# Pixels in slots of 128 rows with the fold divided over three engines, and a new order where the common layer meets the experts

### What is the reference?

```python
t = patches(concat([x] + [shift2d(x, s) for s in shifts]))      # (16, 36, 16*16*5*3)
tn = (t - mu) * rsqrt(var + 1e-5) * ln_weight + ln_bias
h = einsum('bnk,dk->bnd', tn, proj_weight) + proj_bias           # d = 192
h = h + attention(layernorm(h))
y = layernorm(h)
p, routes = max(softmax(y @ Ws + bs)), argmax(...)
out = einsum('tef,efd->ted', gelu(einsum('td,edf->tef', y, W1) + b1), W2) + b2
h = h + where(routes == 0, common, p * out[routes] + (1 - p) * out[0])
```

### What was edited?

The pixels are laid out as six slots of 128 rows of the patch, one of 128 rows around it and one of the other 64. The layer norm's vectors come with the early constants (100 KB) ahead of the pixels. Of the shifts 1 to 4 of the fold, GpSimd multiplies 1 to 3, ScalarE 4, and VectorE only adds. ScalarE squares by halves of the tokens. The projection takes the slots around the patch first, and waits for the last shift later. At the seam, tile 1's transposes go behind `up(0)`, with three filling products ahead of it; VectorE adds tile 0's bias before it copies tile 1, and ScalarE loads the expert biases in another order.

```diff
-            for i in range(4):
-                sp.dma_start(xs[0:ROWS, 2 * i:2 * i + 2], xk[:, 2 * i:2 * i + 2]).then_inc(x_in[i], 16)
-            sp.dma_start(lnw_s[0:ROWS], lnw).then_inc(lnw_in, 16)
-            sp.dma_start(lnb_s[0:ROWS], lnb).then_inc(lnw_in, 16)
+            sp.dma_start(cst[:, 0:EARLY_W], consts[:, 0:EARLY_W]).then_inc(early_in, 16)
+            for i in range(3):
+                sp.dma_start(xs[:, 2 * i:2 * i + 2], xk[:, 2 * i:2 * i + 2]).then_inc(x_in[i], 16)
+            sp.dma_start(xs[:, PS], xk[:, PS]).then_inc(x_in[3], 16)
+            sp.dma_start(xs[0:TOP, PS + 1], xh).then_inc(x_in[4], 16)
             for f in range(SHIFTS):
-                sp.dma_start(pw[0:PIX, f], pk[:, f]).then_inc(pw_in[f], 16)
+                sp.dma_start(pw[:, f], pk[:, f]).then_inc(pw_in[f], 16)
...
-            keep_busy(16, 3)
+            keep_busy(8, 3)
 
-            pe.wait_ge(xc_done, 2)
-            pe.wait_ge(fold, SHIFTS - 1)
+            pe.wait_ge(xc_done, 4)
+            pe.wait_ge(edge_w, 2)
...
-                for s in range(XL):
-                    if s == POOL_SLOTS:
-                        pe.wait_ge(fold_pool, 2 * (SHIFTS - 1))
+                for i, s in enumerate(SLOT_ORDER):
+                    if t == 0 and i in (2, 5):
+                        pe.wait_ge(fold, SHIFTS - 1 if i == 2 else SHIFTS)
...
                 if t == TT - 1:
-                    tile_T(0)
-                    tile_T(1)
                     pe.wait_ge(acc_b, t - 1)
                     b2_terms(t)
+                    tile_T(0)
+                    keep_busy(3, 0)
                     pe.wait_ge(texp_done, 1)
                     pe.wait_ge(w1_in, 32)
                     up(0)
+                    tile_T(1)
...
-            dve.wait_ge(first_w, XL)
-            for f in range(1, SHIFTS):
-                dve.wait_ge(pw_in[f], 16)
-                if f > 1:
-                    dve.wait_ge(fold, f - 1)
-                for s in range(POOL_SLOTS):
-                    c = f * XL + s
-                    ins = nc.vector.scalar_tensor_tensor(
-                        out=weff[0:PIX, s, :], in0=pw[0:PIX, f, s, :], scalar=lnw_s[0:PIX, c:c + 1],
-                        in1=weff[0:PIX, s, :], op0=ALU.mult, op1=ALU.add)
-                ins.then_inc(fold, 1)
+            def add_shift(f, s0, s1):
+
+                nc.vector.tensor_tensor(out=weff[:, s0:s1, :], in0=scaled[:, f - 1, s0:s1, :],
+                                        in1=weff[:, s0:s1, :], op=ALU.add).then_inc(fold, 1)
+            dve.wait_ge(first_w, PS)
+            for f in range(1, SHIFTS - 1):
+                dve.wait_ge(scaled_pool, f)
+                wait(dve, fold, f - 1)
+                add_shift(f, 0, PS)
+            dve.wait_ge(fold, SHIFTS - 2)
+            for s0 in range(0, PS, PS // 2):
+                dve.wait_ge(scaled_act, s0 + PS // 2)
+                add_shift(SHIFTS - 1, s0, s0 + PS // 2)
...
             for t in range(TT):
+                if t == 1:
+                    experts_2 = experts_of(2)
                 if t == TT - 1:
                     xT_out(0)
+                    add_bias(0)
                     xT_out(1)
-                    add_bias(0)
...
+            f = SHIFTS - 1
+            act.wait_ge(pw_in[f], 16)
+            for s in range(PS):
+                nc.scalar.activation(scaled[:, f - 1, s, :], pw[:, f, s, :], ACT.Copy,
+                                     scale=const("lnw")[:, f * PS + s:f * PS + s + 1]).then_inc(scaled_act, 1)
...
-            for f in range(1, SHIFTS):
+            pool.wait_ge(early_in, 16)
+            for f in range(1, SHIFTS - 1):
                 pool.wait_ge(pw_in[f], 16)
...
+                nc.gpsimd.tensor_tensor(out=scaled[:, f - 1], in0=pw[:, f],
+                                        in1=const("lnw")[:, f * PS:(f + 1) * PS].unsqueeze(2)
+                                        .broadcast_to([P, PS, D]), op=ALU.mult).then_inc(scaled_pool, 1)
```

More of the change, by code:

```diff
@@ L18 @@
 DC = D - 128
+PIXELS = C * PATCH * PATCH
+PS = PIXELS // 128
+EDGE = 4 * C * PATCH
 XL = 8
-PIX = C * PATCH * 2
-HALO = 4 * C * PATCH // XL
-ROWS = PIX + HALO
+TOP = EDGE - 128
 SHIFTS = 5
@@ L45 @@
 EPS = 1e-5
-POOL_SLOTS = 6
 PROJ_BANK = (4, 5, 6, 1, 4)
 HN_BANK = (7, 0, 7, 5, 6)
+SLOT_ORDER = (6, 7, 0, 1, 2, 3, 4, 5)
 XN_BANK = (2, 3, 2, 3, 6)
@@ L61, in rows, with depth @@
     return min(P, TOK - t * P)
+def depth(s):
+    return TOP if s == XL - 1 else P
 CONST = {}
 _at = 0
-for _n, _w in (("ident", P), ("upper", P), ("diag", N), ("diag_out", N), ("tri", 64), ("iota", EXP), ("first", EXP),
-               ("steps", 8 * STEPS), ("group", 2 * TILES), ("spare", TT), ("token", TT), ("count", XL)):
+for _n, _w in (("ident", P), ("count", XL), ("lnw", SHIFTS * PS + 2), ("lnb", SHIFTS * PS + 2), ("upper", P), ("diag", N), ("diag_out", N), ("tri", 64), ("iota", EXP), ("first", EXP),
+               ("steps", 8 * STEPS), ("group", 2 * TILES), ("spare", TT), ("token", TT)):
     CONST[_n] = (_at, _at + _w)
@@ L71, with constants @@
 CONST_W = _at
-def constants():
+EARLY_W = CONST["upper"][0]
+def constants(lnw, lnb):
     t = np.zeros((P, CONST_W), np.float32)
@@ L99, in constants, with build @@
     cnt[:, :-1, :] += 1
-    col("count")[:PIX] = cnt.reshape(PIX, XL)
-    col("count")[PIX:ROWS] = 1
+    col("count")[:, :PS] = cnt.reshape(P, PS)
+    col("count")[:, PS:] = 1
+    col("lnw")[:] = lnw
+    col("lnb")[:] = lnb
     return t
-def build(nc, xk, pk, ph, lnw, lnb, pb, wqkv, scale, wout, bout, ws, bs, w1, w1d, w1c, b1, w2, b2, b1c, consts, out):
+def build(nc, xk, xh, pk, ph, ph2, pb, wqkv, scale, wout, bout, ws, bs, w1, w1d, w1c, b1, w2, b2, b1c, consts, out):
     fp32 = mybir.dt.float32
@@ L143, in build @@
         xc = take(XL * TOK, "p (s n) -> p s n", s=XL)
-        pw = take(SHIFTS * XL * D, "p (f s d) -> p f s d", f=SHIFTS, s=XL)
+        pw = take(SHIFTS * PS * D, "p (f s d) -> p f s d", f=SHIFTS, s=PS)
+        pedge = take(2 * D, "p (s d) -> p s d", s=2)
+        scaled = take((SHIFTS - 1) * PS * D, "p (f s d) -> p f s d", f=SHIFTS - 1, s=PS)
         weff = take(XL * D, "p (s d) -> p s d", s=XL)
-        sq = take(XL * TOK, "p (s n) -> p s n", s=XL)
+        sq = xs
         xsum = take(TOK, "p (a n) -> p a n", a=1)
@@ L288, in build @@
         ps = ctx.enter_context(nc.psum_tensor("ps", [P, 8, 512], fp32))
-        x_in = [sem(f"x_in{i}") for i in range(4)]
-        lnw_in, cst_in, count_in, ph_in, wq_in, wo_in, small_in = (sem(f"{n}_in") for n in (
-            "lnw", "cst", "count", "halo_w", "wqkv", "wout", "small"))
+        x_in = [sem(f"x_in{i}") for i in range(5)]
+        cst_in, early_in, ph_in, wq_in, wo_in, small_in = (sem(f"{n}_in") for n in (
+            "cst", "early", "halo_w", "wqkv", "wout", "small"))
         pw_in = [sem(f"pw_in{f}") for f in range(SHIFTS)]
@@ L299, in build @@
             "mean_mm", "centred", "squared", "var_mm", "bias_mm", "bias_ev"))
-        fold, fold_pool, first_w, var_ev, rs_done, proj_mm = (sem(n) for n in (
-            "folded", "folded_pool", "fold_first", "var_ev", "rstd_done", "proj_mm"))
+        fold, scaled_pool, scaled_act, first_w, edge_w, var_ev, rs_done, proj_mm = (sem(n) for n in (
+            "folded", "scaled_by_pool", "scaled_by_act", "fold_first", "edge_weights", "var_ev", "rstd_done",
+            "proj_mm"))
         neg_scale, high_w, low_w, hT_low, last_probs = (sem(n) for n in (
@@ L346, in _ @@
         def _(sp):
[L347 to L352 removed]
+            sp.dma_start(cst[:, 0:EARLY_W], consts[:, 0:EARLY_W]).then_inc(early_in, 16)
[3 more added lines that the diff above has]
+            sp.dma_start(xs[0:TOP, PS + 1], xh).then_inc(x_in[4], 16)
             for f in range(SHIFTS):
[L354 removed]
+                sp.dma_start(pw[:, f], pk[:, f]).then_inc(pw_in[f], 16)
                 if f == 0:
[L356 to L358 removed]
+                    sp.dma_start(pedge[:, 0], ph).then_inc(ph_in, 16)
+                    sp.dma_start(pedge[0:TOP, 1], ph2).then_inc(ph_in, 16)
+            sp.dma_start(cst[:, EARLY_W:], consts[:, EARLY_W:]).then_inc(cst_in, 16)
             sp.dma_start(rowv[0:1, 0:D], pb).then_inc(small_in, 16)
@@ L423, in _, with bias_part @@
             for half_ in range(2):
-                nc.tensor.matmul(ps[0:ROWS, half_, 0:288], ones[0:ROWS, 0:ROWS],
-                                 xsum[0:ROWS, 0, half_ * 288:half_ * 288 + 288], start=True, stop=True)\
+                nc.tensor.matmul(ps[:, half_, 0:288], ones[:, :],
+                                 xsum[:, 0, half_ * 288:half_ * 288 + 288], start=True, stop=True)\
                     .then_inc(mean_mm, 1)
-            pe.wait_ge(lnw_in, 32)
-            pe.wait_ge(ph_in, 16)
+            def bias_part(n, column, rhs, k):
+                o = 32 * (n % 4)
+                return nc.tensor.matmul(ps[o:o + 32, 2, 0:D],
+                                        const("lnb")[0:k, column:column + 1].broadcast_to([k, 32]), rhs,
```

(152 more changed lines are left out.)

19 lines of the change are left out of this document (4 added, 15 removed).

### Where does the old version spend its time?

The page is one execution under the profiler, slowest core; times in us unless marked ns, Lnnn a source line. Parts: engine busy times, 40 slices in busy tenths (PEclk is TensorE's granted clock), DMA queues, the critical chain, the costliest instruction groups (busy, mean ns, idle before and its releaser), DMA issues. The chain is left out here.

```text
span 209.2 us, 5016 instructions
## 1 busy us (share of the span) xinstructions
PE 175.4 (84%) x1803; PEld 136.4 (65%) x1803; DVE 141.7 (68%) x567; ACT 79.1 (38%) x142; POOL 64.1 (31%) x74
## 2 busy tenths in 40 slices
PE   0009994998899989988999988999959699999990
PEld 0005784897699958778788877997823255555580
DVE  2568996746676999999999867673233646666430
ACT  0007825200465534565346362566501222223320
POOL 3000850042100265566754312027000223333351
PEclk9999999799999999999999999999987999999997
DMA  5999996000699800000003910004493155531111
GB/s 131 247 238 252 284 408 255 3 2 0 194 483 419 368 12 3 3 5 2 3 0 88 437 80 3 0 2 123 148 268 106 44 141 138 139 117 41 38 38 38
DMA packets 10828, 27.70 MB, mean 132 GB/s; under 512 B 4418, under 2 KB 7182, under 8 KB 10294
## 3 DMA queue, kind: packets, MB, share of 16 engines
q1 hardware_dynamic: 8534, 22.24, 32.7%
q10 hardware_dynamic: 1280, 3.15, 5.0%
q0 software_dynamic: 992, 2.02, 3.7%
HBM read 24.49 MB, written 2.91 MB: 131 GB/s over the span
## 5 line engine op out<-in xcount | busy, mean ns | idle before, releaser
L1329 ACT ACTIVATE work<-work 128x768 f32<-128x768 f32 x8 | 6.8, 844 | 31.2 <-DVE work L1155 31.2
L741 PE MATMUL ps<-region_experts,work 128*64 x96 | 17.1, 330 | 0.3 <-ACT work L1341 0.3
L743 PE MATMUL ps<-second_down_w,work 128*64 128x192 f32 x96 | 17.1, 330 | 0.0
L481 PE MATMUL ps<-region_tokenizer 120*128 120x192 f32 (+1 forms) x80 | 14.6, 353 | 2.7 <-DVE region_tokenizer L835 2.7
L951 DVE MATCH_REPLACE8 work<-work 128x36 f32<-128x36 f32 x96 | 15.9, 176 | 0.0
L708 PE MATMUL ps<-region_experts,work 128*64 x32 | 13.3, 544 | 2.4 <-DVE work L1146 2.2
L424 PE MATMUL ps<-region_tokenizer,ones 120*120 120x288 f32 x4 | 2.2, 717 | 15.2 <-DVE region_tokenizer L815 15.2
L481 PEld LDWEIGHTS ps<-region_tokenizer 120*128 120x128 f32 (+1 forms) x80 | 12.7, 193 | 3.4 <-issue 3.3
L1427 POOL TENSOR_TENSOR pblk<-work 64x432 f32<-64x432 f32 x14 | 13.0, 926 | 6.3 <-DVE work L964 2.9
L741 PEld LDWEIGHTS ps<-region_experts,work 128*64 128x64 f32 x96 | 12.6, 137 | 3.4 <-issue 2.0
L1474 POOL DMA_INDIRECT out_dram<-work,row_i x8 | 7.9, 990 | 22.4 <-DVE work L1165 22.4
(11 more groups left out here) (183 smaller groups left out, 462.2 us busy)
## 6 DMA issues: line engine op xcount, KB each, us to landing
region_experts<-w_dram SPq DMA_DIRECT2D x1, 4608.0 KB, 20.1
region_experts<-w_dram SPq DMA_DIRECT2D x1, 3072.0 KB, 10.1
region_experts<-b_dram ACTq DMA_DIRECT2D x16, 192.0 KB, 3.9
region_tokenizer<-pk_dram SPq DMA_DIRECT2D x5, 576.0 KB, 15.8
wq_s<-wqkv_dram SPq DMA_DIRECT2D x1, 2304.0 KB, 19.8
region_tokenizer<-xk_dram SPq DMA_DIRECT2D x4, 540.0 KB, 7.8
region_experts<-w1d_dram SPq DMA_DIRECT2D x1, 1536.0 KB, 8.4
xg_scratch<-work SPq DMA_DIRECT2D x2, 388.0 KB
```

The costliest lines, as they stand in the source:

```text
L481: mm = nc.tensor.matmul(ps[o:o + rows(t), PROJ_BANK[t], 0:D], xc[0:ROWS, s, t * P:t * P + rows(t)], weff[0:ROWS, s, :], start=(s < parts), ...
L741: nc.tensor.matmul(ps[0:GS, 5 + par, 0:D], hT[par][:, m, 0:GS], w2s[:, bass.ds(e, 1), m, :], start=(m == 0), stop=(m == FM - 1))
L743: mm = nc.tensor.matmul(ps[GS:P, 5 + par, 0:D], hT[par][:, m, GS:P], wb2[par][:, m, :], start=(m == 0), stop=(m == FM - 1))
```

### How long did it take before?

| | |
|---|---|
| median of 3 runs | 212.43 us (210.08 to 212.67) |
| the profiled execution | 211.25 us, span 209.2 us |
| busy in the span | TensorE 175.4 us (84%), VectorE 141.7 us (68%), ScalarE 79.1 us, GpSimd 64.1 us |

### What did the forecast say?

The prediction took the first loads to bound the front, and tile 1's load and transposes to delay `up(0)` at the seam. From 212.4 us it took 4 us in front and 3.7 us at the seam: 204.7 us, between 199 and 209 us.

### Did it help?

Change in run time: -4.1%.

The changed kernel takes 200.81 us (median of 4 runs, 199.57 to 202.29); the kernel before, run beside it, 211.25 us (208.72 to 212.67). The ratio of the runs compared is 0.9588, with a 95% interval of 0.9516 to 0.966. It is a smaller gain than the two medians say, because the runs of the kernel before spread with TensorE's clock (in 13 later runs, 208.53 to 213.93 us, a mean granted clock of 0.97 in the longest and 0.987 in the shortest), and the ratio leaves its longest out; by the ratio the kernel before takes some 209.4 us and the gain is some 8.6 us.

What follows compares the result with a forecast made beforehand.

Steps and rivals of the forecast that it cites:

- the loads decide in front, and the fold does not: In front: if the attention weights' load lands as before, only 1.3 us of the fold's 5 us reaches the first `h`.
- The front's 4 us: In front: pixels and weights at 330 GB/s end some 5 us sooner; 4 us taken as the likeliest gain.
- The fold's end and the projection's start: In front: the fold should end near 29 us instead of 34.9 us, and the projection start some 5 us sooner.
- The seam's 3.7 us: At the seam: `up(0)` starts near 154.1 instead of 156.28 us, saving 2.2 us; full-clock products and common tile save 1.5 us.
- The way to no gain: Loads stay at 250 GB/s, TensorE idles some 8 us, lower clock costs 2 us; seam's clock falls too; ends near 210.5 us.

### Why was the prediction right, and where its steps missed?

**The main cause** of the gain is the rate of the first loads. Pixels and tokenizer weights on 120 and 96 partitions came at 249 GB/s from 3 to 13 us and 250 GB/s from 13 to 24 us; padded to 128 partitions, with the same row pitch, they came at 397 GB/s from 3 to 13 us, and at 416 GB/s from 9 to 17 us, while the weights came. With the loads padded and nothing else changed, the kernel before fell to 202.8 us, 0.9688 of its time; that is three quarters of the gain of the whole change (0.9588). Its first `h` came at 37.58 us instead of 43.23 us; the changed kernel, which also has the new layout and the divided fold, has it at 37.54 us. With the changed kernel's loads put back on 120 partitions, and the other 8 partitions in two loads of their own, the time was 209.93 us, no better than before; a part of that loss is a gap of some 5 us with 52 to 179 GB/s, which came with the two added loads.

**That the loads decide in front, and the fold does not, was right.** The prediction said that the fold's saving would hide behind the attention weights' load. With the fold put back on VectorE and GpSimd in the changed kernel, the time was 200.33 us against 200.81 us. The new layout was not run apart from the padded loads.

**The front's 4 us were too few.** The rate was assumed to rise to 330 GB/s and rose to 358 GB/s from 3 to 13 us and 407 GB/s from 13 to 24 us; the first `h` came 5.7 us sooner and the first scatter of tokens 5.0 us sooner. Part of this was not in the sum: in the kernel before, TensorE had idled for 2.72 us ahead of the projection and did the first tile at a lower clock in 4.25 us; with the padded loads alone it took 2.84 us.

```profile
35.08 4.25 PE L481 MATMUL ps<-region_tokenizer 120*128 120x192 f32 x16 [2.72 <-DVE region_tokenizer L835]
```

Behind the first `h`, 0.7 us were given back: from the first tile's `h` to the fourth's it is 8.0 us instead of 7.3 us, since a projected tile now takes TensorE 3.16 us at full clock instead of 2.84 us. At each change between slots of 128 rows and the one of 64 its weight loads stand still for 0.22 to 0.23 us:

```profile
30.60 0.30 PEld L489 LDWEIGHTS ps<-region_tokenizer 128*128 128x128 f32 x2
...
31.13 0.29 PEld L489 LDWEIGHTS ps<-region_tokenizer 64*128 64x128 f32 x2 [0.23 <-issue]
31.65 1.92 PEld L489 LDWEIGHTS ps<-region_tokenizer 128*128 128x128 f32 x12 [0.22 <-issue]
```

**The fold's end and the projection's start missed in opposite ways.** The fold was to end near 29 us and ended at 26.1 us; the projection was to start 5 us sooner and started 4.4 us sooner, at 30.71 us. TensorE's own chain in program order, bias products, sums of squares and fillers, is what sets it now. What the projection gains goes through in full: in three other executions with the same front it started at 28.75, 29.34 and 30.23 us, and in all four the first scatter came 104.0 us behind it.

**The seam's 3.7 us were about right, in the sum and in the terms.** The prediction gave 2.2 us to the earlier start of the first expert product and 1.5 us to the products and the common tile at full clock. Measured in the profiled executions, in us:

| kernel | first scatter to first expert product | from there to the last common addition | from there to the end |
|---|---|---|---|
| before | 16.5 | 6.1 | 46.8 |
| before, loads padded | 15.4 | 4.7 | 46.8 |
| changed, old order at the seam | 16.9 | 6.4 | 46.8 |
| the same, seven filling products in the gap | 16.6 | 4.7 | 46.8 |
| changed | 14.2 | 5.1 | 46.4 |
| changed, without its three filling products | 14.2 | 5.1 | 45.5 |

The first product started 2.3 us sooner behind the scatter, and the rest took 1.0 us less. The clock alone is worth 1.4 to 1.6 us there (6.1 and 6.4 us at a fallen clock, 4.7 us at the full one, both with the old order); 0.4 us of it are given back, as the transposes of tile 1 now stand in this stretch. How much the new order gains depends on where the tile loads land with the old one: against the padded loads alone, whose seam kept its clock, it is 0.8 us up to the last common addition, against the old order in the changed kernel 3.9 us. Behind that addition the new order was 0.4 to 1.4 us shorter, a term that the prediction put at nothing; no run shows why.

**The time came out 3.9 us below the forecast, and little of that is the gain.** The sum started from 212.4 us, while the ratio puts the kernel before at 209.4 us: 3.0 us. The gain was forecast at 7.7 us and is some 8.6 us: 0.9 us. In the profiled executions the front brought 1.0 us more than forecast, the seam 0.4 us less, and 0.4 us came from behind the seam.

**The way to no gain did not come about.** It was that the loads stay at 250 GB/s and TensorE, done early, idles behind the split of the attention's weights until its clock falls. The rate rose, and the clock did not fall between 30 and 50 us, as TensorE was busy nearly all the way (8.60 of the 9 us from 41 to 50 us, and without idle time before).

On the loads, the Trainium skill's page "DMA: Bandwidth & Descriptors", in "Rules for kernel authors", asks for 128 partitions for the highest bandwidth; the traces agree, with 397 against 249 GB/s for padded and unpadded loads from 3 to 13 us. The same page, in "Why a DMA increments its semaphore by 16 and not by 1", says that a 96-partition tile is spread over 16 engines like one of 128. By that rule the 96-partition loads should have lost nothing through idle engines, and the busy share agrees: it was 1.01 at 248 GB/s while the weights came on 96 partitions, and 1.01 at 392 GB/s behind them (the kernel before, two stretches; the last two columns are the share and the rate). The engines were slower, not fewer at work; why, no run here shows.

```profile
13.40:25.00 11.60, 9.80 (x95) 6.44 (x96) 10.09 (x8) 7.58 (x15) 3.66 (x4) 1.00 1.01 248
25.00:33.70 8.70, 7.36 (x88) 5.93 (x86) 8.39 (x18) 2.25 (x5) 3.64 (x4) 1.00 1.01 392
```

On the clock, the Trainium skill's page "TensorE: Matmul & The Clock Gate", in "Why this matters for your kernels", warns of idle gaps of TensorE between bursts of products when they are longer than a length that it names. The traces agree that a gap can bring the clock down and differ on the length: with the old order in the changed kernel a gap of 1.67 us, shorter than that, was followed by a granted clock of 0.72.

### What carries over to other kernels?

Look at the rate of the first loads before dividing work over engines: if loads on 128 partitions run visibly faster than the others in the same trace, pad or reshape these to 128, even where it adds bytes (some 18% more bytes here, and 5.6 us sooner at the first `h`). Where several chains end together, give the saving of one only as far as the next one lets it through, and test each alone. A gap of TensorE in front of a burst can cost twice, as a wait and as a lower clock behind it (here behind 1.67 us, not behind 1.05 or 0.60 us); an order that needs one load less ahead of the burst closed it, and seven filling products kept the clock in two of four runs.

### What did the runs show of the hardware that was not expected?

- A load's rate was lower by more than a third when it covered 120 or 96 partitions instead of 128, with equal row pitch and with the DMA engines as busy: 249 against 397 GB/s from 3 to 13 us, and for the weights 250 GB/s from 13 to 24 us against 416 GB/s from 9 to 17 us. Both counts, 120 and 96, gave about the same rate.
- With two loads of 8 partitions added, the rate of all loads together fell to 52 to 179 GB/s for some 5 us; the cause was not isolated.
- At each change between weights of 128 and of 64 rows TensorE's weight loads stood still for 0.22 to 0.23 us; a projected tile, with two such changes, took 3.16 instead of 2.84 us.
- TensorE's clock fell from 1.00 to 0.72 (mean of the next 6 us) behind gaps of 0.64 and 1.67 us with two transposes between them, and stayed at 1.00 behind a gap of 1.05 us.
